# Causal attention: logits of two heads together as three products of 64 rows, with a new bank plan

## Chip, cores and metric

One core of one Trainium2 chip runs the whole program. The metric is the device time in microseconds; less is better. The kernel before was run three times: 1946.44, 1948.78 and 1949.83 us, median 1948.78.

## What is computed

Two transformer layers on x of shape (4, 1024, 128). The change is in the causal attention of the second layer, which has 16 heads of 64:

```python
q = einsum('bsd,hqd->bhsq', x, w_q); k = ...; v = ...
scores = einsum('bhsq,bhtq->bhst', q, k)
weights = softmax(where(causal, -inf, scores) / sqrt(64), axis=-1)
out = einsum('bhst,bhtv->bhsv', weights, v)
y = einsum('bsf,df->bsd', out.transpose(0, 2, 1, 3).reshape(b, s, -1), w_o)
```

The other stages (layer norms, local attention with a global part, two layers of experts) are untouched.

## The kernel before

`causal_attention` runs N = 32 rounds, one for each batch (4) and pair of heads (8). A round has a query tile of 128 tokens per unit and head: 8 tiles by 2 heads, 16 units (`UNITS`). Tile t sees t + 1 key tiles, so a unit has 128 to 1024 columns of logits; long units (4 tiles or more below the diagonal) and short ones alternate. Queries and keys are kept as the sum of a high part, rounded to the type f32r, and a low part that is the rest, to hold the precision.

For a unit the engines work in turn:

- TensorE, `logits` (L1155 to L1157): `qs` holds the high part of one head on 64 partitions and its low part on the other 64; `ks` the same, `ksw` the two halves swapped. `qs` by `ks` gives high by high plus low by low, `qs` by `ksw` the mixed terms: two matmuls over 128 rows for each chunk of up to 512 columns. A matmul of a bf16 mask by the identity closes the unit.
- VectorE, `smallest` (L1288): the smallest of a row (keys carry the sign). ScalarE, `exp` (L1370): the exponential with its sum. VectorE, `normalise` (L1293, L1296).
- TensorE, `turn` (L1166): transposes of the probabilities; ScalarE and VectorE, `evict` (L1379, L1305), copy them to `probT`. TensorE, `values` (L1180): products with v, each head on its own half of the array's columns, once both heads of two query tiles are turned. ScalarE, `keep_output` (L1386).
- For the next round, spread over the slots of this one: `project` (L1099 to L1101 for keys and queries, L1105 for values) into bank 7; ScalarE `keep_projection` copies it to `raw` (L1335), `high` (L1342) rounds each half, VectorE `low` (L1223) takes the rest; SP swaps the halves into `ksw` by DMA (L1044). `output` (L1112) and `add_output` (L1277) use bank 7 too.

Each engine works through its queue in the written order: slot j does the logits of unit j, the `turn` of unit j - 3, the `values` that unit j - 5 completes, and what `PE_SLOTS`, `ACT_SLOTS` and `DVE_SLOTS` name. Long logits have banks 0 and 1, short ones bank 2; long transposes banks 4 and 5, short ones bank 3; `values` bank 6.

Of the kernel before, what the change touches and what calls it, by code (L numbers as in the profile page):

```python
# [15 lines left out]
P = 128  # L16
# [935 lines left out]
def causal_attention(core, io, m):  # L952

# [26 lines left out]
    HIGH_SLOTS = (2, 4, 6, 8)  # L980
    DVE_SLOTS = {0: 2, 1: 4, 2: 8, 3: 9, 6: 10, 7: 14}

    def big(j):

        return sum(UNITS[i][0] >= HB for i in range(j))
    with ExitStack() as ctx:
        def sb(name, shape, dt=F32):
            return ctx.enter_context(nc.sbuf_tensor(name, shape, dt))


        qs = sb("qs", [P, 2, 2, S], F32R); ks = sb("ks", [P, 2, 2, S], F32R)
        raw = sb("raw", [P, 2, 512])
        ksw = sb("ksw", [P, 2, 2, S], F32R)
        v = sb("v", [P, 2, TB, P])
        smin = sb("smin1", [P, UN]); sums = sb("sums1", [P, UN]); recip = sb("recip1", [P, UN])
# [14 lines left out]
        (staged, proj_done, kept, hi_ready, lo_ready, swapped, v_ready, s_done, smin_ready,  # L1010
         exp_done, recip_ready, p_ready, pT_done, pT_act, pT_dve, o_done, o_out, y_done, x_done) = sems(
            nc, ctx, "staged proj_done kept hi_ready lo_ready swapped v_ready s_done smin_ready "
            "exp_done recip_ready p_ready pT_done pT_act pT_dve o_done o_out y_done x_done")
# [3 lines left out]
        bO, bJ = core.bank[6], core.bank[7]  # L1017

# [11 lines left out]
        def entered(it, u, j, lag):  # L1030

            if j >= lag:
                return it, u, j - lag
            return None if isinstance(it, int) and it == 0 else (it - 1, 1 - u, j - lag + UN)

        def complete(old):

            return LAST.index(old[2]) if old and old[2] in LAST else None

        @block.sync  # L1040
        def _(sp):
            def swap(u):
                for h in range(2):
                    sp.dma_start(ksw[h * D1:(h + 1) * D1, u].bitcast(F32), ks[(1 - h) * D1:(2 - h) * D1, u].bitcast(F32)).then_inc(swapped, 16)  # L1044
# [8 lines left out]
            sp.wait_ge(lo_ready, 2)  # L1053
            swap(0)
# [38 lines left out]
        def _(pe):  # L1093
            def project(it, u, n):
# [13 lines left out]

            def output(it, u, n):
                for t in range(HB):  # L1110
# [5 lines left out]
            for n in range(6):  # L1116
                if 1 <= n <= 4:
                    pe.wait_ge(kept, n)
                if n == 5:
                    pe.wait_ge(v_ready, 1)  # L1120
                project(0, 0, n)
                if n == 0:
                    pe.wait_ge(picks_ready, 1)
                    moving = picks[:].rearrange("p e t -> p (e t)")
                    nc.tensor.matmul(bO[:, 0:E * NT], m.earlier[:], moving, start=True, stop=True)
                    nc.tensor.matmul(bO[:, E * NT:2 * E * NT], m.every[:], moving, start=True, stop=True).then_inc(ranks_done, 1)

            def extra(it, u, n):

                if n < 6:  # L1130
                    if n == 0:
                        pe.wait_ge(staged, it + 1)
                        pe.wait_ge(v_ready, 2 * it + 2)
                        after(pe, x_done, 2 * it - 2)
                    elif n < 5:
                        pe.wait_ge(kept, 4 * it + 4 + n)
                    else:
                        pe.wait_ge(v_ready, 2 * it + 3)
                    project(nxt(it), 1 - u, n)
                elif not isinstance(it, int) or it > 0:  # L1140
                    if n == 6:
                        pe.wait_ge(v_ready, 2 * it + 4)
                        pe.wait_ge(o_out, TP * it)
                    else:
                        pe.wait_ge(x_done, 2 * it - 1)
                    output(it - 1, 1 - u, n - 6)
# [743 lines left out]
```

## Time and profile before

| what | value |
|---|---|
| median of 3 runs | 1948.78 us |
| the profiled execution | 1949.94 us |
| its span, first to last instruction | 1948.2 us |
| TensorE matmuls busy (PE) | 1795.8 us, 92% |
| VectorE (DVE) | 1581.4 us, 81% |
| ScalarE (ACT) | 1311.2 us, 67% |
| GpSimd (POOL) | 417.5 us, 21% |

The causal attention takes the stretch from about 538 to 1720 us. Busy time of matmuls is a union of pipelined intervals, so it holds the drain of each; what one matmul costs is better read from one start to the next.

### The profile page before, as it was taken

To read this page: it belongs to the slowest core of one execution; us is meant where nothing else is said; L and a number is where in the kernel's file an instruction comes from. 1 tells how busy PE (TensorE), PEld (TensorE's weight loads), DVE (VectorE), ACT (ScalarE), POOL (GpSimd) and SP (SyncE) were. 2 spreads that over 40 slices of the span, in tenths; PEclk is the share of its full clock that TensorE was granted. 3 is DMA by queue.
4 is the path that set the end of the run, shared out by engine and by line. 5 is a ranking of instruction groups with operands and counts; after the bars stand their busy time and mean duration, and the time that the engine had idled before them with its cause. 6 is when DMAs were issued, how large, how long until landed. Compare 5 with 4: busy or idle time off the path is not lost. (4 is left out here: it accounts for less than half of the span.)

```text
span 1948.2 us, 47149 instructions
## 1 busy us (share of the span) xinstructions
PE 1795.8 (92%) x15172; PEld 1373.1 (70%) x15173; DVE 1581.4 (81%) x3678; ACT 1311.2 (67%) x3629; POOL 417.5 (21%) x671
## 2 busy tenths in 40 slices
PE   5879999999679999999999999999999999979997
PEld 2447777777657777777777777777777777767775
DVE  6885777777888999999999999999999999944445
ACT  1115888888357878878878878778778788733442
POOL 2131222221321121121121221211211211101552
PEclk9996999999679999999999999999999999989999
DMA  2006000000221211211211211211112112131224
GB/s 61 1 26 79 1 0 0 0 0 0 87 55 31 49 34 27 51 30 27 51 30 27 51 30 27 51 30 37 41 30 47 34 27 49 24 93 31 73 67 146
DMA packets 74742, 75.76 MB, mean 39 GB/s; under 512 B 15289, under 2 KB 67138, under 8 KB 70466
## 3 DMA queue, kind: packets, MB, share of 16 engines
q1 hardware_dynamic: 70338, 66.07, 15.1%
q0 software_dynamic: 4352, 9.05, 1.3%
q8 instruction: 25, 0.41, 0.1%
q14 instruction: 27, 0.22, 0.0%
HBM read 22.25 MB, written 18.25 MB: 21 GB/s over the span
## 5 line engine op out<-in xcount | busy, mean ns | idle before, releaser
L1288 DVE TENSOR_REDUCE smin<-psum 128x1 f32<-128x1024 f32 (+7 forms) x512 | 384.1, 750 | 28.4 <-PE psum L1157 24.1
L1370 ACT ACTIVATE prob_long<-psum,smin 128x1024 f32<-128x1024 f32 (+3 forms) x256 | 244.2, 954 | 178.5 <-DVE smin L1288 175.4
L1155 PE MATMUL psum<-ks,qs 128*128 128x512 f32 (+3 forms) x768 | 296.6, 386 | 13.0 <-ACT prob_long L1370 11.4
L1156 PE MATMUL psum<-ksw,qs 128*128 128x512 f32 (+3 forms) x768 | 257.7, 348 | 0.0
L659 ACT ACTIVATE prob<-psum,smin 128x128 f32<-128x128 f32 x512 | 182.7, 385 | 89.9 <-DVE smin L608 89.9
L1166 PE MATMUL psum<-ident,prob_long 128*128 128x128 f32 x1664 | 228.7, 276 | 1.2 <-ACT probT_long L1379 1.2
L806 POOL CAST ws<-wkh 128x128 fp32r<-128x128 f32 x33 | 9.7, 294 | 871.6 <-PE psum L1105 871.5
L1180 PE MATMUL psum<-probT_long,v 128*64 128x256 f32 (+1 forms) x1792 | 193.9, 367 | 0.4 <-ACT probT_long L1379 0.2
L1166 PEld LDWEIGHTS psum<-ident,prob_long 128*128 128x128 f32 x1664 | 178.3, 141 | 12.2 <-issue 10.8
L1155 PEld LDWEIGHTS psum<-ks,qs 128*128 128x128 f32 x768 | 145.5, 189 | 53.5 <-ACT prob_long L1370 33.9
L1296 DVE TENSOR_SCALAR prob_long<-prob_long,recip 128x1024 f32<-128x1024 f32 (+3 forms) x256 | 175.6, 686 | 9.0
L1180 PEld LDWEIGHTS psum<-probT_long,v 128*64 128x64 f32 x1792 | 123.4, 137 | 59.9 <-ACT probT_long L1379 0.5
L1370 ACT ACTIVATE prob_short<-psum,smin 128x128 f32<-128x128 f32 (+3 forms) x256 | 135.8, 530 | 42.0 <-DVE smin L1288 41.8
L1156 PEld LDWEIGHTS psum<-ksw,qs 128*128 128x128 f32 x768 | 146.4, 191 | 15.8
L1379 ACT ACTIVATE probT_long<-psum 128x512 f32<-128x512 f32 x256 | 152.4, 595 | 7.2 <-PE psum L1166 7.2
L608 DVE TENSOR_REDUCE smin<-psum 128x4 f32<-128x512 f32 x128 | 88.5, 692 | 82.8 <-PE psum L747 82.7
L747 PE MATMUL psum<-kw,qe 32*64 32x128 f32 x2048 | 147.4, 284 | 0.0
L747 PEld LDWEIGHTS psum<-kw,qe 32*64 32x64 f32 x2048 | 115.0, 138 | 40.6 <-issue 40.6
L1223 DVE TENSOR_TENSOR qs<-raw,qs 64x512 fp32r<-64x512 f32 x132 | 139.9, 1060 | 3.0
L1305 DVE COPY probT_long<-psum 128x512 f32<-128x512 f32 (+3 forms) x256 | 123.4, 482 | 4.0 <-PE psum L1166 0.9
L1293 DVE RECIPROCAL recip<-sums 128x1 f32<-128x1 f32 x512 | 80.2, 157 | 48.5 <-ACT prob_long L1370 44.5
L1157 PE MATMUL psum<-causal,identb 128*128 128x128 bf16 x512 | 118.2, 231 | 0.0
(253 smaller groups left out, 4032.7 us busy)
## 6 DMA issues: line engine op xcount, KB each, us to landing
ksw<-ks SPq DMA_DIRECT2D x66, 512.0 KB, 5.4
rows_of_slots<-zero SPq DMA_DIRECT2D x9, 528.0 KB, 8.4
xg<-rows_of_slots SPq DMA_DIRECT2D x18, 264.0 KB, 2.7
rows<-rows_of_tokens SPq DMA_DIRECT2D x64, 64.0 KB, 4.8
yg<-results_of_tokens SPq DMA_DIRECT2D x16, 256.0 KB, 4.2
rows_of_tokens<-xn SPq DMA_DIRECT2D x8, 256.0 KB, 2.3
out_x<-x SPq DMA_DIRECT2D x8, 256.0 KB, 3.0
results_of_tokens<-ys,dest POOLq DMA_INDIRECT x72
```

Source lines behind the costliest of these rows:

```text
L659: last = nc.scalar.activation(prob[:, h, :], bS[g % 2][:, (h % Q4) * P:(h % Q4 + 1) * P], ACT.Exp, bias=smin[:, h:h + 1], scale=-1.0, accu ...
L747: last = nc.tensor.matmul(bS[g % 2][w * W:(w + 1) * W, h * P:(h + 1) * P], qe[32 * g:32 * g + 32, u, h, w * W:(w + 1) * W], kw[32 * g:32 * ...
L1155: nc.tensor.matmul(bS[j % 2][:, o:e], qs[:, u, h, q], ks[:, u, h, o:e], start=True, stop=False, skip_group_check=True)
L1156: nc.tensor.matmul(bS[j % 2][:, o:e], qs[:, u, h, q], ksw[:, u, h, o:e], start=False, stop=(e < n), skip_group_check=True)
L1166: last = nc.tensor.transpose(bP[j % 2][:, k * P:(k + 1) * P], prob[j % 2][:, j % NP // 2, k * P:(k + 1) * P], core.ident[:])
L1180: last = nc.tensor.matmul(bO[h * D1:(h + 1) * D1, t * P:2 * P], v[:, u, k, h * D1:(h + 1) * D1], turned[:, h, k, t:2, :].rearrange("p t q ...
L1223: last = nc.vector.tensor_tensor((ks, qs)[w][other, u, h, cols], raw[own, n % 2, :], (ks, qs)[w][own, u, h, cols].bitcast(F32), ALU.subtract)
L1288: nc.vector.tensor_reduce(smin[:, j:j + 1], bS[j % 2][:, 0:(qt + 1) * P], AX.X, ALU.min).then_inc(smin_ready, 1)
L1296: nc.vector.tensor_scalar(p, p, recip[:, j:j + 1], None, ALU.mult).then_inc(p_ready, 1)
L1305: nc.vector.tensor_copy(probT[1][:, h, HB:qt + 1, qt % 2, :], bP[0][:, HB * P:(qt + 1) * P].rearrange("p (k q) -> p k q", q=P)).then_inc(p ...
L1370: nc.scalar.activation(prob[j % 2][:, j % NP // 2, 0:n], bS[j % 2][:, 0:n], ACT.Exp, bias=smin[:, j:j + 1], scale=-1.0, accum_out=sums[:, ...
L1379: nc.scalar.activation(probT[qt // HB][:, h, 0:k, qt % 2, :], bP[j % 2][:, 0:k * P].rearrange("p (k q) -> p k q", q=P), ACT.Copy).then_inc ...
```

## The change

The two heads of a tile become one unit of 8 (`UNITS` = 7, 0, 6, 1, 5, 2, 4, 3), with head 0 on partitions 0 to 63 and head 1 on 64 to 127. High and low parts get tensors of their own (`qh`, `ql`, `kh`, `kl`); `raw`, `ksw` and the swap by DMA go. The logits of a chunk are three products of 64 rows for each head (high by high, high by low, low by high; low by low is left out), the heads alternating. A mask matmul for each head closes the unit. `high` is one copy out of bank 7 and `low` one subtraction out of it.

A long pair's logits take banks 0 to 3, a short pair's two of them; transposes go through banks 4 and 5 in pieces of at most four tiles, in turn. The values of the two long pairs of tiles (t = 3 and t = 2) are cut in two halves, with other work between. The slots give way to an order written out for each engine, in which the end of a round stands among the start of the next.

```diff
-    UN = 2 * TB
     HB = 512 // P
-    UNITS = [(t, h) for n in range(TB // 2) for h in range(2) for t in (TB - 1 - n, n)]
-    TP = TB // 2
-    LAST = sorted(max(UNITS.index((2 * n + t, h)) for t in range(2) for h in range(2)) for n in range(TP))
-    TPAIRS = [UNITS[i][0] // 2 for i in LAST]
-    NP = 4
-    TURN, VALUES, KEEP = 3, 5, 5
-    PE_SLOTS = (0, 1, 4, 6, 7, 9, 10, 14)
-    ACT_SLOTS = (0, 3, 5, 6, 8, 9)
-    HIGH_SLOTS = (2, 4, 6, 8)
-    DVE_SLOTS = {0: 2, 1: 4, 2: 8, 3: 9, 6: 10, 7: 14}
-    def big(j):
-        return sum(UNITS[i][0] >= HB for i in range(j))
+    UNITS = (7, 0, 6, 1, 5, 2, 4, 3)
+    UN = len(UNITS)
+    PIECES = [(j, h, c) for j in range(UN) for h in range(2) for c in range(2 if UNITS[j] >= HB else 1)]
+    NPC = len(PIECES)
+    TPAIRS = (3, 0, 2, 1)
+    LAST = [max(UNITS.index(2 * t), UNITS.index(2 * t + 1)) for t in TPAIRS]
...
-        qs = sb("qs", [P, 2, 2, S], F32R); ks = sb("ks", [P, 2, 2, S], F32R)
-        raw = sb("raw", [P, 2, 512])
-        ksw = sb("ksw", [P, 2, 2, S], F32R)
+        qh = sb("qh", [P, 2, S], F32R); ql = sb("ql", [P, 2, S], F32R)
+        kh = sb("kh", [P, 2, S], F32R); kl = sb("kl", [P, 2, S], F32R)
...
-        bS = [core.psum[:, 0:2, :].rearrange("p a c -> p (a c)"), core.bank[2]]
-        bP = [core.psum[:, 4:6, :].rearrange("p a c -> p (a c)"), core.bank[3]]
         bO, bJ = core.bank[6], core.bank[7]
+        def logit_bank(j, h):
+            a = 2 * (j // 2 % 2)
+            if UNITS[j] >= HB:
+                a = a if h == 0 else 2 - a
+                return core.psum[:, a:a + 2, :].rearrange("p a c -> p (a c)")
+            return core.bank[a + h]
+        def piece(j, h, c):
+            return PIECES.index((j, h, c))
+        def turned_bank(j, h, c):
+            return core.bank[4 + piece(j, h, c) % 2]
...
-            for it in range(N):
+            for it in range(NT - 2):
                 sp.wait_ge(lo_ready, 4 * it + 6)
-                swap(1 - it % 2)
-                if it + 2 < NT:
-                    fetch(it + 2)
-            sp.wait_ge(swapped, 2 * 16 * (N + 1))
+                fetch(it + 2)
...
             def logits(it, u, j):
-                qt, h = UNITS[j]
+                qt = UNITS[j]
                 n = (qt + 1) * P
-                after(pe, exp_done, UN * it + j - 1)
+                if j == 0:
+                    pe.wait_ge(lo_ready, 4 * it + 4)
+                after(pe, exp_done, 2 * UN * it + 2 * j - (0 if qt >= HB else 1))
                 q = slice(qt * P, (qt + 1) * P)
                 for o in range(0, n, 512):
                     e = min(o + 512, n)
-                    nc.tensor.matmul(bS[j % 2][:, o:e], qs[:, u, h, q], ks[:, u, h, o:e], start=True, stop=False, skip_group_check=True)
-                    nc.tensor.matmul(bS[j % 2][:, o:e], qs[:, u, h, q], ksw[:, u, h, o:e], start=False, stop=(e < n), skip_group_check=True)
-                nc.tensor.matmul(bS[j % 2][:, n - P:n], core.identb[:], m.causal[:], start=False, stop=True, skip_group_check=True).then_inc(s_done, 1)
-            def turn(it, u, j):
-                qt, h = UNITS[j]
-                pe.wait_ge(p_ready, UN * it + j + 1)
-                after(pe, pT_act, UN * it + j - 1)
-                for k in range(qt + 1):
-                    if k == HB:
-                        after(pe, pT_dve, big(UN) * it + big(j))
-                    last = nc.tensor.transpose(bP[j % 2][:, k * P:(k + 1) * P], prob[j % 2][:, j % NP // 2, k * P:(k + 1) * P], core.ident[:])
+                    for i, (left, right) in enumerate(((qh, kh), (qh, kl), (ql, kh))):
+                        for h in range(2):
+                            hs = slice(h * D1, (h + 1) * D1)
+                            nc.tensor.matmul(logit_bank(j, h)[:, o:e], left[hs, u, q], right[hs, u, o:e],
+                                             start=(i == 0), stop=(i == 2 and e < n), skip_group_check=True)
+                for h in range(2):
+                    last = nc.tensor.matmul(logit_bank(j, h)[:, n - P:n], core.identb[:], m.causal[:], start=False, stop=True, skip_group_check=True)
+                last.then_inc(s_done, 1)
+            def turn(it, u, j, h, c):
+                i = piece(j, h, c)
+                pe.wait_ge(p_ready, 2 * UN * it + 2 * j + h + 1)
+                jb, hb, cb = PIECES[i - 2]
+                back = 0 if i >= 2 else 1
+                if cb == 0:
+                    after(pe, pT_act, 2 * UN * (it - back) + 2 * jb + hb + 1)
+                else:
+                    after(pe, pT_dve, UN * (it - back) + jb + hb + 1)
+                first, end = tiles(j, c)
+                bank = turned_bank(j, h, c)
+                for k in range(first, end):
+                    last = nc.tensor.transpose(bank[:, (k - first) * P:(k - first + 1) * P], prob[j % 2][:, h, k * P:(k + 1) * P], core.ident[:])
                 last.then_inc(pT_done, 1)
...
+                middle = (qt + 2) // 2 if qt >= HB else 0
+                for k in (range(middle) if half == 0 else range(middle, qt + 2)):
+                    r = 0 if k <= qt else 1
                     for h in range(2):
-                        last = nc.tensor.matmul(bO[h * D1:(h + 1) * D1, t * P:2 * P], v[:, u, k, h * D1:(h + 1) * D1],
-                                                turned[:, h, k, t:2, :].rearrange("p t q -> p (t q)"),
+                        last = nc.tensor.matmul(bO[h * D1:(h + 1) * D1, r * P:2 * P], v[:, u, k, h * D1:(h + 1) * D1],
+                                                turned[:, h, k, r:2, :].rearrange("p t q -> p (t q)"),
...
+            def step(it, u, here=True, earlier=True):
+                if here:
+                    logits(it, u, 0)
+                    project(it, u, 0)
+                if earlier:
+                    turn(it - 1, 1 - u, 7, 0, 0)
+                    turn(it - 1, 1 - u, 7, 1, 0)
+                    values(it - 1, 1 - u, 2, 0)
+                if here:
+                    logits(it, u, 1)
+                if earlier:
+                    values(it - 1, 1 - u, 2, 1)
+                if here:
+                    turn(it, u, 0, 0, 0)
+                    turn(it, u, 0, 0, 1)
+                    logits(it, u, 2)
+                    turn(it, u, 0, 1, 0)
+                    turn(it, u, 0, 1, 1)
+                if earlier:
+                    values(it - 1, 1 - u, 1, 1)
+                if here:
+                    turn(it, u, 1, 0, 0)
+                    logits(it, u, 3)
+                    turn(it, u, 1, 1, 0)
+                    project(it, u, 1)
+                    turn(it, u, 2, 0, 0)
+                    turn(it, u, 2, 0, 1)
+                    logits(it, u, 4)
+                    turn(it, u, 2, 1, 0)
+                    turn(it, u, 2, 1, 1)
+                    project(it, u, 2)
+                    turn(it, u, 3, 0, 0)
+                    values(it, u, 3, 0)
+                    project(it, u, 3)
+                    logits(it, u, 5)
+                    turn(it, u, 3, 1, 0)
+                    values(it, u, 3, 1)
+                    turn(it, u, 4, 0, 0)
+                    turn(it, u, 4, 0, 1)
+                    project(it, u, 4)
+                    logits(it, u, 6)
+                    values(it, u, 0, 1)
+                    turn(it, u, 4, 1, 0)
+                    turn(it, u, 4, 1, 1)
+                    project(it, u, 5)
+                    logits(it, u, 7)
+                    turn(it, u, 5, 0, 0)
+                if earlier:
+                    output(it - 1, 1 - u, 0)
+                if here:
+                    turn(it, u, 5, 1, 0)
+                    turn(it, u, 6, 0, 0)
+                    turn(it, u, 6, 0, 1)
+                if earlier:
+                    output(it - 1, 1 - u, 1)
+                if here:
+                    turn(it, u, 6, 1, 0)
+                    turn(it, u, 6, 1, 1)
+            step(0, 0, earlier=False)
+            step(1, 1)
+            with pe.Fori(1, N // 2) as c:
+                step(c * 2, 0)
+                step(c * 2 + 1, 1)
+            step(N, 0, here=False)
...
-            def low(u, n, before):
+            def subtract_high(u, n):
                 w, c = n // 2, n % 2
                 cols = slice(c * 512, (c + 1) * 512)
-                dve.wait_ge(hi_ready, before + 1)
-                for h in range(2):
-                    own, other = slice(h * D1, (h + 1) * D1), slice((1 - h) * D1, (2 - h) * D1)
-                    last = nc.vector.tensor_tensor((ks, qs)[w][other, u, h, cols], raw[own, n % 2, :], (ks, qs)[w][own, u, h, cols].bitcast(F32),
-                                                   ALU.subtract)
-                last.then_inc(lo_ready, 1)
+                nc.vector.tensor_tensor((kl, ql)[w][:, u, cols], bJ[:], (kh, qh)[w][:, u, cols].bitcast(F32), ALU.subtract).then_inc(lo_ready, 1)
...
+            def step(it, u, here=True, earlier=True):
+                if here:
+                    smallest(it, u, 0, 0)
+                    smallest(it, u, 0, 1)
+                    normalise(it, u, 0, 0)
+                    smallest(it, u, 1, 0)
+                    smallest(it, u, 1, 1)
+                    normalise(it, u, 0, 1)
+                    normalise(it, u, 1, 0)
+                    normalise(it, u, 1, 1)
+                    evict(it, u, 0, 0)
+                    low(it, u, 0)
+                    smallest(it, u, 2, 0)
+                    smallest(it, u, 2, 1)
...
-            def keep_projection(n, before):
-                after(act, lo_ready, before - 1)
-                nc.scalar.activation(raw[:, n % 2, :], bJ[:], ACT.Copy).then_inc(kept, 1)
-            def high(u, n, before):
+            def copy_high(u, n):
                 w, c = n // 2, n % 2
-                act.wait_ge(kept, before + 1)
-                for h in range(2):
-                    own = slice(h * D1, (h + 1) * D1)
-                    last = nc.scalar.activation((ks, qs)[w][own, u, h, c * 512:(c + 1) * 512], raw[own, n % 2, :], ACT.Copy)
-                last.then_inc(hi_ready, 1)
-            def keep_values(it, u, n):
+                nc.scalar.activation((kh, qh)[w][:, u, c * 512:(c + 1) * 512], bJ[:], ACT.Copy).then_inc(hi_ready, 1)
...
+            def step(it, u, here=True, earlier=True):
+                if earlier:
+                    exp(it - 1, 1 - u, 7, 0)
+                    evict(it - 1, 1 - u, 5, 1)
+                    evict(it - 1, 1 - u, 6, 0)
+                    exp(it - 1, 1 - u, 7, 1)
+                    keep_output(it - 1, 1 - u, 0)
+                    evict(it - 1, 1 - u, 6, 1)
+                if here:
+                    exp(it, u, 0, 0)
+                if earlier:
+                    evict(it - 1, 1 - u, 7, 0)
+                if here:
+                    exp(it, u, 0, 1)
+                if earlier:
+                    evict(it - 1, 1 - u, 7, 1)
+                if here:
+                    exp(it, u, 1, 0)
+                    exp(it, u, 1, 1)
+                    evict(it, u, 0, 0)
+                    high(it, u, 0)
+                if earlier:
+                    keep_output(it - 1, 1 - u, 2)
+                if here:
+                    evict(it, u, 0, 1)
+                    exp(it, u, 2, 0)
+                    exp(it, u, 2, 1)
+                    evict(it, u, 1, 0)
+                    evict(it, u, 1, 1)
+                    exp(it, u, 3, 0)
+                    exp(it, u, 3, 1)
```

The remaining lines of the VectorE and ScalarE orders go on in the same way; per round TensorE does 8 `logits`, 24 pieces of `turn`, 6 blocks of `values`, 6 `project` and 2 `output`.

## Rows read from the trace of the kernel before

**Rows 1.** Busy time by stretch: window, its us, busy us per engine, clock.

```profile
999.77:1035.78 36.01, 34.54 (x261) 26.84 (x260) 32.85 (x67) 28.41 (x68) 6.91 (x11) 1.00 0.16 37
560.00:1720.00 1160.00, 1104.51 (x8305) 858.14 (x8304) 1047.53 (x2108) 906.36 (x2106) 214.90 (x344) 1.00 0.16 36
```

**Rows 2.** Waits of TensorE, 620 to 1700 us: total us, times, longest.

```profile
PE psum L1180 <- ACT oT L1386: 20.9, 30, 0.8
PE psum L1105 <- ACT v L1346: 12.5, 30, 0.4
PE psum L1155 <- ACT prob_long L1370: 8.2, 30, 0.3
...
PEld psum L1155 <- ACT prob_long L1370: 29.0, 59, 0.5
PEld psum L1180 <- ACT oT L1386: 24.0, 29, 0.8
```

**Rows 3.** Timeline of TensorE, one logits unit of 1024 columns: start, us.

```profile
1027.16 0.50 PE L1155 MATMUL psum<-ks,qs 128*128 128x512 f32 x1
1027.49 0.39 PE L1156 MATMUL psum<-ksw,qs 128*128 128x512 f32 x1
1027.72 0.39 PE L1155 MATMUL psum<-ks,qs 128*128 128x512 f32 x1
...
1028.19 0.23 PE L1157 MATMUL psum<-causal,identb 128*128 128x128 bf16 x1
1028.26 0.61 PE L1166 MATMUL psum<-ident,prob_short 128*128 128x128 f32 x4
```

**Rows 4.** Timeline of TensorE around a block of value products.

```profile
1011.22 0.23 PE L1157 MATMUL psum<-causal,identb 128*128 128x128 bf16 x1
1011.38 3.46 PE L1180 MATMUL psum<-probT_long,v 128*64 128x256 f32 x32
1014.77 0.88 PE L1166 MATMUL psum<-ident,prob_long 128*128 128x128 f32 x6
```

**Rows 5.** Timeline of TensorE in earlier stages: an untiled group and a tiled one.

```profile
79.62 1.88 PE L457 MATMUL psum<-we,xs 128*128 128x512 f32 x4
...
305.54 1.10 PE L768 MATMUL psum<-probT,vp 128*32 128x64 f32 x64
```

**Rows 6.** Groups by line and form, TensorE: busy us, mean ns of one.

```profile
L1166 PE MATMUL psum<-ident,prob_long 128*128 128x128 f32 x1664 | 228.7, 276 | 1.2 <-ACT probT_long L1379 1.2
...
L1156 PEld LDWEIGHTS psum<-ksw,qs 128*128 128x128 f32 x768 | 146.4, 191 | 15.8
...
L457 PE MATMUL psum<-we,xs 128*128 128x512 f32 x128 | 62.3, 611 | 0.7 <-DVE x L374 0.5
...
L768 PEld LDWEIGHTS psum<-probT,vp 128*32 128x32 f32 x2048 | 30.8, 112 | 5.6 <-issue 5.6
```

**Rows 7.** Groups by line and form: the splitting, and an addition out of PSUM.

```profile
L1223 DVE TENSOR_TENSOR qs<-raw,qs 64x512 fp32r<-64x512 f32 x132 | 139.9, 1060 | 3.0
L1223 DVE TENSOR_TENSOR ks<-raw,ks 64x512 fp32r<-64x512 f32 x132 | 90.7, 687 | 6.0 <-ACT ks L1342 3.0
L1342 ACT ACTIVATE ks<-raw 64x512 fp32r<-64x512 f32 x132 | 82.4, 624 | 0.8
L1335 ACT ACTIVATE raw<-psum 128x512 f32<-128x512 f32 x132 | 78.8, 597 | 21.7 <-PE psum L1101 20.8
L1277 DVE TENSOR_TENSOR x<-x,psum 128x512 f32 x60 | 40.8, 680 | 0.0
```

**Rows 8.** Groups by line and form: what stands between two long pairs' logits.

```profile
L1288 DVE TENSOR_REDUCE smin<-psum 128x1 f32<-128x896 f32 x64 | 69.5, 1086 | 3.6 <-PE psum L1157 0.2
L1370 ACT ACTIVATE prob_long<-psum,smin 128x896 f32<-128x896 f32 x64 | 64.5, 1008 | 6.3 <-DVE smin L1288 4.0
L1370 ACT ACTIVATE prob_short<-psum,smin 128x256 f32<-128x256 f32 x64 | 30.3, 474 | 5.5 <-DVE smin L1288 5.4
L1379 ACT ACTIVATE probT_short<-psum 128x256 f32<-128x256 f32 x64 | 24.0, 375 | 0.0
```

More of the change, by code:

```diff
@@ L1093, in _, with projection @@
         def _(pe):
-            def project(it, u, n):
+            def projection(it, n):
                 if n < 4:
@@ L1107, in project @@
                 last.then_inc(proj_done, 1)
-            def output(it, u, n):
+            for n in range(6):
+                if 1 <= n <= 4:
+                    pe.wait_ge(lo_ready, n)
+                if n == 5:
+                    pe.wait_ge(v_ready, 1)
+                projection(0, n)
+                if n == 0:
+                    pe.wait_ge(picks_ready, 1)
+                    moving = picks[:].rearrange("p e t -> p (e t)")
+                    nc.tensor.matmul(bO[:, 0:E * NT], m.earlier[:], moving, start=True, stop=True)
+                    nc.tensor.matmul(bO[:, E * NT:2 * E * NT], m.every[:], moving, start=True, stop=True).then_inc(ranks_done, 1)
+            pe.wait_ge(v_ready, 2)
+            def project(it, u, n):
+                if n == 0:
+                    pe.wait_ge(staged, it + 1)
+                if n == 0:
+                    after(pe, x_done, 2 * it - 2)
+                elif n == 1:
+                    after(pe, lo_ready, 4 * it + 5)
+                elif n == 2:
+                    after(pe, lo_ready, 4 * it + 6)
+                elif n == 3:
+                    after(pe, lo_ready, 4 * it + 7)
+                elif n == 4:
+                    after(pe, lo_ready, 4 * it + 8)
+                elif n == 5:
+                    after(pe, v_ready, 2 * it + 3)
+                projection(nxt(it), n)
+            def output(it, u, n):
+                if n == 0:
+                    pe.wait_ge(o_out, 4 * it + 4)
+                if isinstance(it, int) and it == N - 1 and n == 0:
+                    pe.wait_ge(v_ready, 2 * N + 2)
+                elif isinstance(it, int) and it == N - 1:
+                    pe.wait_ge(x_done, 2 * N - 1)
+                elif n == 0:
+                    after(pe, v_ready, 2 * it + 6)
+                elif n == 1:
+                    after(pe, x_done, 2 * it + 1)
                 for t in range(HB):
@@ L1185, in slot @@
-            def slot(it, u, j):
-                if j < UN:
-                    if j == 0:
-                        pe.wait_ge(lo_ready, 4 * it + 4)
-                        pe.wait_ge(swapped, 2 * 16 * (it + 1))
-                    logits(it, u, j)
-                old = entered(it, u, j, VALUES)
-                n = complete(old)
-                if n is not None:
-                    values(old[0], old[1], n)
-                old = entered(it, u, j, TURN)
-                if old and old[2] < UN:
-                    turn(*old)
-                for n in range(8):
-                    if PE_SLOTS[n] == j:
-                        extra(it, u, n)
@@ L1202, in step @@
-            def step(it, u):
-                for j in range(UN):
-                    slot(it, u, j)
-            steps(pe, N, step)
-            for j in range(UN, UN + VALUES):
-                slot(N - 1, 1, j)
-            pe.wait_ge(v_ready, 2 * N + 2)
-            pe.wait_ge(o_out, TP * N)
-            output(N - 1, 1, 0)
-            pe.wait_ge(x_done, 2 * N - 1)
-            output(N - 1, 1, 1)
+                if half == 1:
+                    last.then_inc(o_done, 1)
+            def step(it, u, here=True, earlier=True):
[56 more added lines that the diff above has]
+                    turn(it, u, 6, 1, 1)
@@ L1267, in _ @@
             for n in range(4):
-                low(0, n, n)
+                dve.wait_ge(hi_ready, n + 1)
+                subtract_high(0, n)
                 if n == 1:
@@ L1330, in _ @@
+            step(0, 0, earlier=False)
+            step(1, 1)
+            with dve.Fori(1, N // 2) as c:
+                step(c * 2, 0)
+                step(c * 2 + 1, 1)
+            step(N, 0, here=False)
         @block.scalar
         def _(act):
-            def keep_projection(n, before):
-                after(act, lo_ready, before - 1)
-                nc.scalar.activation(raw[:, n % 2, :], bJ[:], ACT.Copy).then_inc(kept, 1)
-            def high(u, n, before):
+            def copy_high(u, n):
@@ L1413, in swiglu_experts @@
+            step(0, 0, earlier=False)
+            step(1, 1)
+            with act.Fori(1, N // 2) as c:
+                step(c * 2, 0)
+                step(c * 2 + 1, 1)
+            step(N, 0, here=False)
 def swiglu_experts(core, io, m):
```

270 lines of the change are left out of this document (126 added, 144 removed).

## The prediction

> **What bounds the kernel now.** I read the busy times by stretch first. The attention loop makes 32 rounds (4 batches by 8 pairs of heads), and one round in its steady part lasts 36.01 us; the whole loop is some 1160 of the 1948 us span [rows 1]. In that round TensorE's matmuls are busy for 34.54 us, VectorE 32.85, ScalarE 28.41, at a granted clock of 1.00, the 2.4 GHz level [rows 1]. So TensorE sets the round, VectorE stands close behind, and only what shortens TensorE's round counts 32 times.
>
> Second, the waits of TensorE over 1080 us (30 rounds): its matmuls sat idle 20.9 + 12.5 + 8.2 = 41.6 us, 1.39 us a round: for the output bank to be copied (L1386), for the projection bank (L1346), for an exponential to free the logits bank (L1370) [rows 2]. Two groups of weight loads alone waited 29.0 + 24.0 = 53.0 us, 1.77 us a round [rows 2]; a load's wait shows sooner than a matmul's, since the last matmul's drain is counted as busy. I take 2.0 us a round as waiting, 34.0 us as TensorE's own work.
>
> Third, TensorE's timeline, for what a matmul costs from its start to the next start. In a unit of 1024 columns the first 512-column matmul takes 0.33 us (1027.16 to 1027.49), the next 0.23 (to 1027.72), the causal mask 0.07 (1028.19 to 1028.26) [rows 3]. So the first matmul of a unit costs some 0.09 more than its stream.
>
> **The change part by part, per round.**
>
> *Streaming of the logits.* Query tiles of 128 to 1024 keys give 12 chunks per head: 6 of 512 columns, 2 each of 384, 256 and 128. Before: two matmuls over all 128 rows (high and low halves stacked) per chunk and head, 48 in all: 24 x 0.23 + 8 x 0.18 + 8 x 0.12 + 8 x 0.09 = 8.64 us (0.18 and 0.12 are 0.23 in proportion to the columns, 0.09 for 128 is an estimate above its proportion, for the weight load of 0.105 us, below, that a short stream hides only in part). After: three products over 64 rows per chunk and head, 72 matmuls, alternating between rows 0 to 63 (head 0) and 64 to 127 (head 1), into different banks. If the two of an alternation run side by side, there are 36 steps of the same lengths: 8.64 x 36/48 = 6.48 us, a gain of 2.16. If not, 72 single steps: 12.96 us, a loss of 4.32. Less than one stream's time a pair cannot take, since each still passes all its columns. These are the two bounds.
>
> Does the trace show tiles of the array side by side? Not of different rows, but of different columns. A plain 512-column f32 pass costs (1.88 - 0.61)/3 = 0.42 us [rows 5, 6], so 0.21 for 256 columns. The value products, 28 passes of 256 and 4 of 128 columns on alternating halves of the columns, would take 28 x 0.21 + 4 x 0.11 = 6.3 us singly, and the 32 took 3.39 (1011.38 to 1014.77) [rows 4]: pairs overlap fully. The 64 passes on quarters of the columns lie at most 1.10/64 = 0.017 us apart, where a lone one of 64 columns would take 0.42/8 = 0.053 [rows 5]: at least three overlap. That is the nearest row, so I take the side-by-side end, 6.48 us.
>
> The Trainium skill ("TensorE: Matmul & The Clock Gate", section on packing small matmuls) says that tiles on different rows run concurrently and gives 3.07x for four of them; no run so far shows it for rows. By that figure an estimate for the 36 steps would be 6.48 x 4/3.07 = 8.4 us, most of the gain lost.
>
> *Switching the shape of the array.* Entering the value products takes 0.16 us from the mask matmul's start (1011.22 to 1011.38) against 0.07 where transposes follow [rows 3, 4]: 0.09 more. Their stream at half the lone prices, 28 x 0.107 + 4 x 0.054 = 3.21 us, ends 0.17 to 0.18 before the next transpose starts [rows 4]. So a block in another shape costs some 0.25 us. The new logits need one such block per pair of units, 8 a round, and their weights are 128 columns wide instead of 64: I add 0.05 and take 0.30. They replace 16 first-matmul costs of 0.09: 8 x 0.30 - 16 x 0.09 = +0.96 us. Below: if rows cost no switch, 8 x 0.09 - 1.44 = -0.72. Above: 0.45 each, +2.2. Two of the four blocks of value products are now cut in two: 2 x 0.25 = +0.50. The Trainium skill ("TensorEngine Tiling (Array Packing)", key properties) says that a change of tiling mode drains the engine, which speaks against this change; the 0.25 us here agree with it.
>
> TensorE's own work: -2.16 + 0.96 + 0.50 = -0.70 us. The 16 masks, 72 transposes and the projections are the same instructions in another order.
>
> *Splitting into high and low.* VectorE loses eight half-height subtractions a round, (139.9 + 90.7)/33 = 6.99 us, and gets four of 128x512 out of PSUM, as L1277, 0.68 each: 2.72 [rows 7]. So 32.85 falls to 28.6 us. ScalarE loses the copies to `raw` and the halves (L1335; L1342 shows ks, and qs costs the same): (78.8 + 2 x 82.4)/33 = 7.38, and gets four copies of 0.60: 28.41 to 23.4 us. On a kernel bound by TensorE this is worth nothing directly; it is worth the waits. The two 512 KB swaps of `ks` per round leave SP; their transfers lay a whole round ahead, so nothing is gained there. The price: the projection bank is held for a copy and a subtraction, not a copy, about 0.7 us longer, four times. In the written order a project step has 3 to 9 us of other TensorE work before the next, so I cost it at nothing; without that cover it is 2.8 us. Before the first round that cover is missing, but there VectorE's work on the routing ends last; nothing counted.
>
> *The new bank plan.* A long pair's logits now fill banks 0 to 3, so the next long pair's must wait for all exponentials of the short pair between. From the end of the tile-6 pair's logits to the start of the tile-5 pair's, TensorE has by the written order 8 transposes (0.96), one value block (12 x 0.107 + 4 x 0.054 + 0.25 = 1.75), 2 transposes (0.24), the tile-1 logits (3 x 0.12 + 2 x 0.07 + 0.30 = 0.80), a projection (0.33 + 2 x 0.23 = 0.79), 7 transposes (0.84): 5.38 us, a transpose at (0.88 - 0.28)/5 = 0.12 [rows 4, 6]. What must end meanwhile: mask to visible 0.23, reduction 1.09, two exponentials 1.01 each, two copies of 256 columns 0.375 each, two exponentials of 256 columns 0.474 each: 5.04 us [rows 3, 8]. It fits with 0.34 to spare. Around tile 7 the same sum gives 5.6 against 6.4, before the next round's first logits about 3.5 against 3.4 to 3.7; around tile 5, 6 against 9. So the waits of 2.0 us should fall, but not to zero: two of four places are tight. I take 0.7 us: -1.3. Below zero waits, -2.0; above as before, 0.
>
> *Sum.* -0.70 - 1.30 = -2.0 us a round, 32 rounds: -64 us. The profiled execution took 1949.94 us, 1.74 more than its span, 1.2 over the median of the runs, 1948.78. 1949.9 - 64 = **1886 us**, a round of 34.0. The floor is the chain: with zero waits and free switches the loop through VectorE (28.6 us busy) and ScalarE still asks for about 33 us, so -3.0 x 32 = -96: 1853.
>
> **The rivals.**
>
> *The two heads do not overlap.* 72 single steps: 6.48 us more than forecast, less some 0.6 of waits that vanish: a round of 39.9, 32 x 3.9 = +125: 2075 us. The place is the logits; the forecast's gain is gone once a pair step is 2.0/36 = 0.056 us above its stream. For it: no row shows two row halves at once, and different rows add into the same columns' paths. Against it: columns overlap in full. 14 in 100.
>
> *Weight loads of the two heads go one behind the other.* A load lasts 112 ns for 32 columns, 191 for 128 [rows 6]: 0.82 ns a column, 0.105 us for 128. Two in a row are 0.21, so steps for 384, 256 and 128 columns rise to 0.23: 36 x 0.23 = 8.28, 1.8 more, a round of 35.8: 1943 us. Against it: the passes 0.017 us apart each load 32 columns, 0.026 us, so loads overlap between column tiles. 9 in 100.
>
> *No load while the same rows are at work.* Then each step pays 0.105: 36 x 0.105 = 3.8, a round of 37.8: 2007 us. Against it: full-height matmuls follow each other 0.23 us apart [rows 3], which would be 0.32. 3 in 100. The Trainium skill ("TensorE: Matmul & The Clock Gate", section on packing) says that a load overlaps a running matmul only where the row group differs; by [rows 3] it overlaps here already on the same rows.
>
> *The waits stay.* If the four-bank plan gives back the 1.3 us, only 0.70 x 32 = 22 us remain: 1928. The two tight places speak for it, the 4.3 and 5.0 us freed on VectorE and ScalarE against. 15 in 100. If they grow past 2.7 us a round the kernel is slower, 1955 to 1990: 7 in 100.
>
> **How the numbers follow.** The forecast case, 1855 to 1925, gets 52. With the waits kept (15) and the loads in line (9) a range of 1855 to 1955 holds about 79; that of the forecast case alone is 1855 to 1925. A change under 0.2% (4 us) could not be told from none. Faster: 52 + 15 + 5 of the 9 = 72; same: 5; slower: 14 + 3 + 6 = 23.
>
> **What would show it.** A round of 34.0 us; in it 512-column pair steps 0.23 us apart (0.46 would refute the overlap); 128- and 256-column steps at 0.12 (0.21 would mean loads in line); 0.3 us lost around each logits block; VectorE near 28.6 and ScalarE near 23.4 us busy; TensorE waiting under 1 us a round, mostly for exponentials ahead of the tile-5 and tile-7 logits. The prediction is wrong if pair steps stretch, or if those waits exceed 2 us.

## The result, and the profile after

The changed kernel takes 1931.83 us (median of 4 runs, 1929.20 to 1934.81) against 1949.30 of the kernel before on the same chip: 0.9904 of its time [0.9888, 0.9919]. That is 17.5 us faster, where 63 were forecast. Its profiled execution took 1932.46 us, its span 1930.7.

Two rounds of the changed kernel, each from the start of a projection to the same matmul of the next round (window, us, busy us and instructions of PE, PEld, DVE, ACT, POOL, granted clock, DMA share, GB/s), answer to [rows 1]:

```profile
1000.52:1035.69 35.17, 34.18 (x288) 25.36 (x286) 29.45 (x62) 24.12 (x59) 5.98 (x11) 1.00 0.02 8
1035.69:1071.17 35.48, 34.26 (x287) 25.48 (x285) 29.45 (x62) 24.19 (x59) 5.98 (x11) 1.00 0.03 8
```

Rounds of these two lengths alternate (the loop's body holds two); before, each took 36.0. In the mean the round is 35.33 us: it fell by 0.68, not 2.0. VectorE and ScalarE lost about what was forecast (28.6 and 23.4), at the same 2.4 GHz level of the clock.

TensorE's waits, 620 to 1680 us (total us, times, longest), against [rows 2]:

```profile
PE psum L1137 <- DVE x L1327: 21.5, 30, 0.8
PE psum L1173 <- ACT probT_short L1458: 8.3, 30, 0.3
PE psum L1154 <- issue: 3.3, 14, 0.2
...
PEld psum L1137 <- DVE x L1327: 27.2, 30, 1.0
```

All three matmul waits of before are gone. In their place the second output product (L1137) waits in each round for VectorE's addition `x <- x, psum` (L1327), which must clear the output bank, and a transpose (L1173) waits for the copy that frees one of the two banks of the transposes. The third line is a pause ahead of a round's first logits, in every second round, for which the profile names no releaser; with it goes the difference between the two rounds.

TensorE's timeline around a 1024-column pair of logits (start, us from its start to its modelled end, count):

```profile
1017.29 1.16 PE L1137 MATMUL psum<-woT,oT 128*128 x8 [0.76 <-DVE x L1327]
1018.29 0.72 PE L1173 MATMUL psum<-ident,prob_long 128*128 128x128 f32 x5
1018.94 0.50 PE L1154 MATMUL psum<-kh,qh 64*128 64x512 f32 x2
1019.28 0.40 PE L1154 MATMUL psum<-kl,qh 64*128 64x512 f32 x2
1019.51 0.39 PE L1154 MATMUL psum<-kh,ql 64*128 64x512 f32 x2
1019.74 0.40 PE L1154 MATMUL psum<-kh,qh 64*128 64x512 f32 x2
1019.97 0.39 PE L1154 MATMUL psum<-kl,qh 64*128 64x512 f32 x2
1020.20 0.39 PE L1154 MATMUL psum<-kh,ql 64*128 64x512 f32 x2
1020.52 0.29 PE L1157 MATMUL psum<-causal,identb 128*128 128x128 bf16 x2
...
1034.42 0.28 PE L1154 MATMUL psum<-kh,qh 64*128 64x256 f32 x2
1034.54 0.28 PE L1154 MATMUL psum<-kl,qh 64*128 64x256 f32 x2
1034.66 0.28 PE L1154 MATMUL psum<-kh,ql 64*128 64x256 f32 x2
```

Each line is both heads (x2). A step is 0.23 us for 512 columns (1019.28 to 1019.51) and 0.12 for 256: the heads run side by side and their loads are not in line. But the first step of the block costs 0.34 (1018.94 to 1019.28) and the last 0.32 (1020.20 to 1020.52).

VectorE (DVE) and GpSimd (POOL) ahead of that wait show where it begins, 3 us earlier:

```profile
1012.49 0.55 DVE L1342 TENSOR_SCALAR prob_long<-prob_long,recip 128x640 f32<-128x640 f32 x1
...
1014.04 0.69 DVE L1333 TENSOR_REDUCE smin<-psum 128x1 f32<-128x512 f32 x1 [0.67 <-PE psum L1157]
1014.65 0.15 DVE L1339 RECIPROCAL recip<-sums 128x1 f32<-128x1 f32 x1
1014.84 1.80 DVE L1342 TENSOR_SCALAR prob_long<-prob_long,recip 128x640 f32<-128x640 f32 x1
1016.56 0.67 DVE L1327 TENSOR_TENSOR x<-x,psum 128x512 f32 x1
```
```profile
1013.94 2.35 POOL L808 TENSOR_TENSOR xsb<-xh,xl 128x1024 f32<-128x1024 f32 x1
```

The same normalisation (L1342) takes 0.55 us alone and 1.80 beside GpSimd's addition `xsb <- xh, xl` (L808); it ends 0.35 after it. The reduction out of PSUM at 1014.04, also beside it, keeps its 0.69. Behind the stretched one stands the addition L1327, and for that TensorE waits. This fits a rule of the Trainium skill ("SBUF — State Buffer", section "Who interferes with whom"): VectorE has a pair of ports of its own and one that it shares with GpSimd, as a lock held for a whole instruction. A VectorE instruction with at most one input in SBUF stays clear of it, except in the modes that use both pairs, which a `tensor_scalar` like this normalisation can enter and a reduction cannot. No run here shows the ports themselves; e1 and e5 below show that the addition is the cause.

Where the 17.5 us come from, by the two traces: first logits to last output product fell from 1165.6 to 1140.0 us, -25.6; the stretch from the first projection to the first logits grew from 14.4 to 17.8, +3.4; the stages before it, which the change leaves alone, took 3.6 more in this execution, and those after 1.2. (The first projection starts anywhere from 537.7 to 542.9 in the 12 traces of this study, whatever the kernel.)

### The profile page after: what moved, and what is told of

It is laid out like the page before. It is cut to its first block and busy times, and to the rows that moved or that the text cites. A ratio compares the mean times of both kernels' runs of the same rounds, so it can differ in the third digit from the quotient of the medians.

```text
span 1930.7 us, 49261 instructions
## 1 busy us (share of the span) xinstructions
PE 1788.7 (93%) x15940; PEld 1329.9 (69%) x15941; DVE 1467.6 (76%) x3546; ACT 1170.2 (61%) x3365; POOL 389.0 (20%) x671
## 5 line engine op out<-in xcount | busy, mean ns | idle before, releaser
L1333 DVE TENSOR_REDUCE smin<-psum 128x1 f32<-128x768 f32 (+7 forms) x512 | 368.6, 751 | 113.1 <-PE psum L1157 109.9
L1173 PE MATMUL psum<-ident,prob_long 128*128 128x128 f32 x1664 | 237.3, 278 | 10.6 <-ACT probT_short L1458 9.3
L1173 PEld LDWEIGHTS psum<-ident,prob_long 128*128 128x128 f32 x1664 | 185.6, 141 | 40.0 <-issue 32.5
L1342 DVE TENSOR_SCALAR prob_long<-prob_long,recip 128x1024 f32<-128x1024 f32 (+3 forms) x256 | 206.0, 805 | 9.1
L1191 PE MATMUL psum<-probT_long,v 128*64 128x256 f32 (+1 forms) x1792 | 207.8, 371 | 0.0
L1154 PE MATMUL psum<-kh,qh 64*128 64x512 f32 (+3 forms) x768 | 157.2, 405 | 6.8 <-issue 3.3
L1154 PE MATMUL psum<-kl,qh 64*128 64x512 f32 (+3 forms) x768 | 134.0, 344 | 0.0
L1154 PE MATMUL psum<-kh,ql 64*128 64x512 f32 (+3 forms) x768 | 133.9, 344 | 0.0
L1458 ACT ACTIVATE probT_short<-psum 128x128 f32<-128x128 f32 (+3 forms) x256 | 111.0, 434 | 12.6 <-PE psum L1173 11.1
L1154 PEld LDWEIGHTS psum<-kh,qh 64*128 64x128 f32 x768 | 72.4, 185 | 65.6 <-issue 23.7
L659 ACT ACTIVATION_READ_ACCUMULATOR prob<-psum,smin 128x1 f32 x512 | 114.8, 224 | 0.0
L1173 PE MATMUL psum<-ident,prob_short 128*128 128x128 f32 x640 | 108.8, 276 | 1.0 <-ACT probT_long L1458 1.0
```

What stands on the lines that cost most here:

```text
L659: last = nc.scalar.activation(prob[:, h, :], bS[g % 2][:, (h % Q4) * P:(h % Q4 + 1) * P], ACT.Exp, bias=smin[:, h:h + 1], scale=-1.0, accu ...
L1154: nc.tensor.matmul(logit_bank(j, h)[:, o:e], left[hs, u, q], right[hs, u, o:e], start=(i == 0), stop=(i == 2 and e < n), skip_group_check= ...
L1173: last = nc.tensor.transpose(bank[:, (k - first) * P:(k - first + 1) * P], prob[j % 2][:, h, k * P:(k + 1) * P], core.ident[:])
L1191: last = nc.tensor.matmul(bO[h * D1:(h + 1) * D1, r * P:2 * P], v[:, u, k, h * D1:(h + 1) * D1], turned[:, h, k, r:2, :].rearrange("p t q ...
L1333: nc.vector.tensor_reduce(smin[:, j, h:h + 1], logit_bank(j, h)[:, 0:n], AX.X, ALU.min).then_inc(smin_ready, 1)
L1342: nc.vector.tensor_scalar(p, p, recip[:, j, h:h + 1], None, ALU.mult).then_inc(p_ready, 1)
```

## The experiments

Theory: a cost that the forecast had left out, GpSimd's addition, holds VectorE in each round and sets the wait; and each block in the shape of half the rows costs 0.3 us, with nothing coming off. Rivals: the waits come from the bank plan; the halves do not overlap fully; the prologue sets the difference.

The runs were made in groups, each on one chip. The kernel before took 1949.30 us beside the changed kernel, 1953.57 beside e1, e2, e4 and e5, 1951.85 beside e3, e6, e8 and e10, and 1949.83 beside e11 and e12; ratios are to it. A difference between runs of two groups is good to some 4 us.

**e1_sum_once.** The changed kernel; GpSimd adds `xsb` only when the batch changes. (Its value depends on the batch alone, so the output is the same.)

```diff
-emit_stage(nc, m, batch_of(nxt(it)), pair_of(nxt(it)))
+emit_stage(nc, m, batch_of(nxt(it)), pair_of(nxt(it)), batch_of(nxt(it)) != batch_of(it))
```

> The changed kernel, but GpSimd adds xh and xl into xsb only where the batch changes (4 times, the same values) and not in every round. Theory A: GpSimd's 2.35 us addition stretches VectorE's normalise of the tile-4 pair (1.80 us instead of 0.55), this delays the first add_output, and the second output product waits 0.76 us for it. Then the round falls from 35.17 to about 34.2 us and the time by about 28 us, to some 1904. Theory B: the waits at the end of the round come from the two banks of the transposes; then the round falls by under 0.3 us, the time by under 10 us.

Measured: 1898.98 us, 0.9721 [0.9707, 0.9734]: 33 us under the changed kernel (36 by the two ratios). The shorter of its two alternating rounds, which take 34.24 and 34.39 us, and its waits (lines moved by 2):

```profile
1001.58:1035.82 34.24, 34.00 (x286) 25.45 (x284) 28.31 (x62) 24.12 (x59) 3.50 (x12) 1.00 0.03 8
```
```profile
PE psum L1175 <- ACT probT_short L1460: 8.5, 31, 0.3
...
PE psum L1139 <- DVE x L1329: 3.9, 5, 0.8
```

The wait of 0.8 us stands 5 times where it stood 30 times, VectorE is at 28.31 us, and the normalisation that stood in the addition's way is at its 0.55 again:

```profile
1002.70 0.55 DVE L1344 TENSOR_SCALAR prob_long<-prob_long,recip 128x640 f32<-128x640 f32 x1
```

**e5_before_sum_once.** The kernel before with the same edit.

> The kernel before, with the same edit: GpSimd adds into xsb only where the batch changes. There the addition stretches one subtraction of a low part (2.27 us instead of 0.69). Theory A allows a gain where VectorE is needed in time: of its 1.5 us a round up to 1.4 us of waits (the logits bank, the projection bank) hang on VectorE; I expect 0.3 to 0.9 us a round, 10 to 30 us off 1949. If TensorE alone sets that round, nothing changes.

Measured: 1916.07 us, 0.9808 [0.9793, 0.9822], 37.5 us under the kernel before on the same chip. So GpSimd's addition cost the kernel before as much:

```profile
1000.90:1035.62 34.72, 34.20 (x263) 26.81 (x262) 31.39 (x67) 28.41 (x67) 3.69 (x10) 1.00 0.17 38
```
```profile
PE psum L1107 <- ACT v L1348: 12.5, 30, 0.4
PE psum L1182 <- ACT oT L1388: 3.3, 5, 0.7
...
PE psum L1157 <- ACT prob_long L1372: 1.1, 4, 0.3
```
```profile
L1225 DVE TENSOR_TENSOR qs<-raw,qs 64x512 fp32r<-64x512 f32 x120 | 88.7, 740 | 2.7
```

Of the three waits of [rows 2], those for `oT` (20.9) and `prob_long` (8.2) are all but gone with that one addition; that for `v` stays at 12.5. The `qs` subtraction is at 740 ns, 1060 in [rows 7]. Without the addition in either kernel the change is worth 17.1 us (1916.07 to 1898.98), a round of 34.72 to 34.32 in the mean of its two.

**e12_same_rows.** Both heads' logits from rows 0 to 63, so that no two products can run side by side; head 1's logits are computed from head 0.

```diff
-hs = slice(h * D1, (h + 1) * D1)
+hs = slice(0, D1)
```

> The changed kernel, but the products of both heads take their operands from partitions 0 to 63, so head 1's logits are computed from head 0's queries and keys: the same 72 matmuls a round, none on different rows. If the overlap of the two row halves carries the change, the 72 run one by one: 6.48 us more stream a round, less at most 1.3 us of waits, 5.2 to 6.5 us a round, 2097 to 2140 us. If two matmuls also overlap on the same rows, it stays near 1932.

Measured: 2129.37 us, 1.092 [1.0898, 1.0942]: 197.5 us over the changed kernel. A 384-column step is 0.35 us there (1003.14 to 1003.49):

```profile
1002.68 0.61 PE L1154 MATMUL psum<-kh,qh 64*128 64x384 f32 x2
1003.14 0.51 PE L1154 MATMUL psum<-kl,qh 64*128 64x384 f32 x2
1003.49 0.51 PE L1154 MATMUL psum<-kh,ql 64*128 64x384 f32 x2
```

In the changed kernel it is 0.17. The overlap is there, and worth more than the whole gain.

**e2_heads_apart.** All products of head 0 stand ahead of those of head 1, in the same banks.

```diff
-for o in range(0, n, 512):
-    for i, (left, right) in enumerate(...):
-        for h in range(2):
+for h in range(2):
+    for o in range(0, n, 512):
+        for i, (left, right) in enumerate(...):
```

> The changed kernel, but all products of head 0 of a unit come ahead of those of head 1, so that only the last of the one and the first of the other stand on different rows side by side. If the alternating heads run at the same time, as the steps of 0.23 us for two matmuls of 512 columns say, this adds about 5.0 us of stream to each round (12.96 less 8 overlaps of some 0.2, against 6.48); with the 1.3 us of waits partly swallowed the round becomes 38.9 to 40.2 us, the time 2050 to 2090. If order does not matter, it stays at 1932.

Measured: 2008.94 us, 1.0284 [1.0265, 1.0303], slower, but by less than expected. The last section tells why.

**e3_more_switches.** In the four long units of a round the diagonal chunk comes first, then the masks, then the other chunk: one more block in half rows in each, four a round.

```diff
-for o in range(0, n, 512):
+for o in reversed(range(0, n, 512)):
     ...
+    if e == n: both masks
```

> The changed kernel, but in each of the four long pairs of a round the chunk with the diagonal comes first, then the two masks, then the other chunk: the same matmuls, one more change to 64-row tiles and back per long pair. Theory: a block in another shape costs 0.34 to 0.43 us (entering, first matmul, leaving), four more a round add 1.4 to 1.7 us, 44 to 55 us in all, to about 1980. Rival: the blocks cost 0.1 us or less, and the time stays under 1945.

Measured: 1971.49 us, 1.0101 [1.0082, 1.0121]: 39.7 over the changed kernel, 39.7/32/4 = 0.31 us per block. That is the price of a block as a whole: entering the shape, its first product, and leaving.

**e11_mask_ahead.** e1_sum_once with the prologue of e4 (below), and 7 throwaway bf16 matmuls a round between transposes and tiled blocks: does an entry cost so much only where transposes stand before it?

```diff
+if j in (0, 2, 3, 4):
+    nc.tensor.matmul(logit_bank(j, 0)[:, 0:P], core.identb[:], m.causal[:], ...)
```

The same line stands ahead of three blocks of value products.

> As the kernel with both edits (1891.6 us), but a throwaway bf16 matmul of 128 columns stands ahead of each tiled block that follows f32 transposes or comes so in the written order (four of the logits, three of the value products; its result is overwritten). Theory: a change of shape right after f32 transposes costs about 0.2 us, after a bf16 matmul 0.09, so that the extra matmul of some 0.06 us pays for itself: 0 to 0.4 us a round less, 1878 to 1892 us. Rival: what stands before does not matter, and seven matmuls cost 0.4 to 0.5 us a round, about 1905 to 1908.

Measured: 1912.07 us, 0.9807 [0.9793, 0.982]; its like without them, e6, took 1891.64. So 20.4/32/7 = 0.09 us for each added matmul and nothing back, 4 us beyond the rival's range: the entry's price does not hang on transposes standing right before it.

**e8_order_before_tiles.** As e6, with two pieces of transposes moved from behind a value block to ahead of it, and two from behind a projection to ahead of it.

```diff
+turn(it, u, 0, 0, 0)
+turn(it, u, 0, 0, 1)
 values(it - 1, 1 - u, 2, 1)
-turn(it, u, 0, 0, 0)
-turn(it, u, 0, 0, 1)
...
+turn(it, u, 2, 0, 0)
+turn(it, u, 2, 0, 1)
 project(it, u, 1)
-turn(it, u, 2, 0, 0)
-turn(it, u, 2, 0, 1)
```

> As the kernel with both edits, but on TensorE the tile-7 transposes come ahead of the second half of the value products (so that value products, not transposes, stand before the tile-6 logits), and the projection stands between the tile-6 transposes and the tile-5 logits. Theory: entering 64-row tiles costs about 0.2 us after transposes and 0.0 to 0.1 after projections, and one change less is made; 0.3 to 0.6 us a round, 10 to 19 us less than that kernel. Rival: the price does not hang on what stands before, or the transposes now wait for VectorE; no change or slower.

Measured: 1918.79 us, 0.9828 [0.9813, 0.9843], 27 over e6. The moved transposes come too early for the copies that free their bank, so the run says nothing on the price of the shapes:

```profile
PE psum L1171 <- ACT probT_short L1456: 23.7, 60, 0.5
```

**e10_values_whole.** As e6, with the two cut value blocks whole again.

```diff
 values(it - 1, 1 - u, 2, 0)
+values(it - 1, 1 - u, 2, 1)
 logits(it, u, 1)
-values(it - 1, 1 - u, 2, 1)
...
-values(it, u, 3, 0)
 project(it, u, 3)
...
+values(it, u, 3, 0)
 values(it, u, 3, 1)
```

> As the kernel with both edits, but the value products of the two long pairs of tiles are not cut in two: two blocks of another shape less in each round. Theory: 0.25 us each, up to 0.5 us a round, 8 to 16 us less. Rival: the cut covers a wait (the tile-0 logits and the tile-7 chain come 1.1 us later), which takes back as much or more.

Measured: 1936.17 us, 0.9919 [0.9904, 0.9933], 44.5 over e6. Its waits:

```profile
PE psum L1084 <- DVE ql L1265: 35.9, 30, 1.2
PE psum L1152 <- ACT prob_short L1446: 10.4, 30, 0.4
```

The halves between two projections and ahead of a short pair's logits are the cover for a bank's release. The cut costs two blocks and saves these waits, 1.5 us a round.

**e4_own_banks** and **e6_sum_once_own_banks.** The six projections ahead of the first round write to six banks instead of one; e6 adds the edit of e1.

```diff
-projection(0, n)
+projection(0, n, core.bank[n])
```

> The changed kernel, but before the first round the six projections go into banks 0 to 5 instead of all through bank 7, so that none waits for the copy and the subtraction of the one before. Theory: the longer hold of bank 7, which I cost at nothing, is what makes the stretch from the first projection to the first logits 17.8 us against 14.4 before; it should fall to about 10 to 12 us and the time by 5 to 8 us, to some 1925. Rival: the routing work on VectorE ends last there, and nothing is gained (under 2 us).

> The changed kernel with both edits that helped: the sum xh plus xl only where the batch changes, and own banks for the six projections before the first round. If the two places are independent, the gains add: 1932 less 33 less 9, about 1890 us. If the shorter start only moves the first round into a wait for GpSimd or the projections, it stays near 1899.

Measured: e4 1923.11 us, 0.9846 [0.9832, 0.9859]; e6 1891.64 us, 0.9692 [0.9678, 0.9707], the fastest of all. First projection to first logits fell from 17.8 us to 8.1 and 8.2. The changed kernel there:

```profile
544.41 0.80 PE L1082 MATMUL psum<-xh,ws 128*128 128x512 f32 x1 [0.83 <-DVE kl L1268]
...
547.48 0.79 PE L1082 MATMUL psum<-xh,ws 128*128 128x512 f32 x1 [1.41 <-DVE kl L1268]
...
559.20 0.80 PE L1154 MATMUL psum<-kh,qh 64*128 64x512 f32 x2 [0.69 <-ACT v L1420]
```

Each projection waits for the copy and the subtraction of the one before.

## Why the prediction was wrong in size

Right: the sign; the two heads side by side, with steps of 0.23, 0.17 and 0.12 us; loads not in line; VectorE and ScalarE relieved. The row-packing figure of the Trainium skill ("TensorE: Matmul & The Clock Gate", section on packing small matmuls: 3.07 for four tiles), which would have made 8.4 us of the 36 steps, is not what the trace shows for two tiles: from 256 columns on the steps take a single stream's time.

First step that failed, *"They replace 16 first-matmul costs of 0.09"*, the credit of 1.44 us. Most of that cost was never there. In the kernel before, ten of the 16 units of a round follow transposes or output products:

```profile
1000.31 1.04 PE L1166 MATMUL psum<-ident,prob_long 128*128 128x128 f32 x8
1001.11 0.48 PE L1155 MATMUL psum<-ks,qs 128*128 128x512 f32 x1
1001.43 0.39 PE L1156 MATMUL psum<-ksw,qs 128*128 128x512 f32 x1
```

The first product takes 0.32 us to the next start, but eight transposes and it together take 1.12 (1000.31 to 1001.43), about eight ordinary steps of 0.11 and one of 0.23: what the product takes beyond its stream, the last transpose ahead of it lacks (0.03 us instead of 0.11). The unit of [rows 3] from which I read the 0.09 stood behind a pause (0.43 us after a projection's product that takes 0.23). So at most 6 x 0.09 = 0.54 us were there to save, and by the forecast's other terms -2.16 + 2.40 + 0.50 - 0.54 = +0.20, instead of -0.70; the runs show 0.00, and the rest is not traced to a line. The 0.30 a block was right (0.31 in e3).

TensorE's own work came out unchanged. Taking off the waits that the round still shows, read from one start to the next, the kernel before has 34.72 - 0.87 = 33.85 us (e5: 0.57 for `v`, 0.30 ahead of the unit of [rows 3]) and the changed one 34.24 - 0.39 = 33.85 (e1: a transpose's bank). If the 0.30 is counted as work, the change saves that much, still under half of the 0.70. Logits steps got shorter, and what stands around the tiled blocks took it.

Second, *"I take 0.7 us: -1.3"*, the waits. The round of before had 36.01 - 33.85 = 2.16 us beyond its own work, as forecast (2.0), but the changed one has 35.33 - 33.85 = 1.48, a gain of 0.68. The gap lies in the cause: I put the waits of [rows 2] down to busy VectorE and ScalarE and to the banks, while 1.29 us a round of them came from GpSimd's addition (e5). It stayed in the change; only its victim moved. In the kernel before it was the second of two `qs` subtractions, 2.97 us for a pair that takes 1.39 elsewhere in the round:

```profile
1010.05 2.66 POOL L808 TENSOR_TENSOR xsb<-xh,xl 128x1024 f32<-128x1024 f32 x1
1010.98 2.97 DVE L1223 TENSOR_TENSOR qs<-raw,qs 64x512 fp32r<-64x512 f32 x2
```

Now it is the normalisation ahead of L1327: 35.33 - 34.32 = 1.01 us a round (e1). The row was there: `qs` 1060 ns beside `ks` 687 for the same shape in [rows 7]. I counted those 373 ns as load that the change removes.

Third, *"there VectorE's work on the routing ends last; nothing counted"*: the prologue grew by 3.4 us, for the reason that I had priced inside the round only.

Together 32 x (0.70 + 0.62) + 3.4 = 45.6 of the 46 us missed. Two more parts nearly cancel: the stages that the change leaves alone and the tail took 3.6 and 1.2 longer in this execution, and the beginning and end of the loop gave 3.8 (25.6 less 32 x 0.68), which I did not look into. At the two places of the bank plan that I called tight no matmul waits for an exponential, so the four banks of the logits are not what cost; the two banks of the transposes cost the 0.39 above.

Still open: why the first matmul of a block in half rows costs 0.11 us over its stream and the one that leaves it 0.09. The runs price it and exclude the transposes before it, no more. Open too is the pause ahead of every second round.

## What to carry to other kernels

When two instructions of one line and shape have means that differ, look on the other engines for what runs beside the slow one before calling it load: the cause survives a change and picks a new victim. Count each entry and exit of a tile shape as a cost; before crediting the extra time of a first matmul, look whether the step ahead of it is short by as much. When a bank is held longer, reprice every place that uses it, the prologue too.

## What the runs showed of the hardware, not expected

Products on free rows do not wait for those listed ahead of them on busy rows. With head 1's three behind head 0's (e2), a 384-column unit still takes what the alternation takes (mask 0.72 us after the first product, in both orders), and in the 1024-column unit 12 products take 9 steps:

```profile
1014.73 0.49 PE L1154 MATMUL psum<-kh,qh 64*128 64x512 f32 x1 [0.27 <-issue]
1015.06 0.39 PE L1154 MATMUL psum<-kl,qh 64*128 64x512 f32 x1
1015.29 0.39 PE L1154 MATMUL psum<-kh,ql 64*128 64x512 f32 x1
1015.29 0.62 PE L1154 MATMUL psum<-kh,qh 64*128 64x512 f32 x2
1015.63 0.51 PE L1154 MATMUL psum<-kl,qh 64*128 64x512 f32 x2
1015.86 0.51 PE L1154 MATMUL psum<-kh,ql 64*128 64x512 f32 x2
1016.09 0.39 PE L1154 MATMUL psum<-kh,qh 64*128 64x512 f32 x1
...
1016.87 0.28 PE L1157 MATMUL psum<-causal,identb 128*128 128x128 bf16 x2
```

The trace does not name the rows, but two products start at 1015.29 within 0.01 us, and on the same rows a 384-column step alone takes 0.17 (e12: 0.35 for two). So I take the second for head 1's: it begins three steps in, while three more of head 0, listed ahead of it, have not started. The Trainium skill ("TensorE: Matmul & The Clock Gate", section on packing small matmuls) has matmuls start strictly in order; as recorded here they did not across rows, and the measurement decides.

The clock entered in the prologue: from 541.39 to 559.20 us the changed kernel's granted clock was 0.50, the 1.2 GHz level, while projections waited, as it was in the 14.4 us of the kernel before, and e6's was 0.75 in the mean of its 8.2 us, without the gaps between the projections; its fourth projection already ran at 0.23 us a product instead of 0.43.
